# Four graph layers on one core: turning x without TensorE, and the inverse deviation on VectorE

## The diff under test

x is no longer turned by TensorE and copied by ScalarE. For each pair of blocks one VectorE instruction turns all 32x32 squares of the pair (128 x 1024 floats) into a buffer `sq`, and sixteen DMAs, issued by SyncE, move the squares between the four groups of 32 partitions into `xT`. The product reads `xT` as its stationary operand with a stride of 8 elements. For the first pair the sixteen moves are made by four DMAs from HBM ahead of the VectorE instruction. The power on GpSimd is replaced by a seed from the bits and three Newton steps on VectorE: two seed operations and nine small ones per pair, of 8 or 12 columns.

```diff
+def exchange_groups(sp, turned, squares, sem):
+    n = squares.shape[1] // 4
+    for c in range(4):
+        for r in range(4):
+            sp.dma_start(turned[32 * c:32 * (c + 1), r * n:(r + 1) * n],
+                         squares[32 * r:32 * (r + 1), c * n:(c + 1) * n]).then_inc(sem, DMA)
...
-        xT, x1T, xx = sb("p_xT", [P, 2, BLK]), sb("p_x1T", [P, 2, BLK]), sb("p_xx", [P, 4, BLK])
+        xT, x1T, xx = sb("p_xT", [P, 2, 2 * BLK]), sb("p_x1T", [P, 2, BLK]), sb("p_xx", [P, 4, BLK])
...
             for t in range(0, NB + 12, 2):
+                m = t // 2 - 1
+                if m >= 1 and live(m, NB // 2):
+                    sp.wait_ge(squared_x, m)
+                    after(sp, product, 2 * m - 2)
+                    exchange_groups(sp, xT[:, m % 2], sq, xT_in[m % 2])
                 m = t // 2
...
-                q = Turn(0, t - 1, 1 << 16)
-                if q.live(QB):
-                    lo, hi = batch(q)
-                    pool.wait_ge(guarded, q.b + 1)
-                    after(pool, applied, 2 * (q.b - 1), NB)
-                    after(pool, e_applied, q.b - 2)
-                    nc.gpsimd.tensor_tensor(rs[:, q.of(2), lo:hi], guard[:, q.of(2), lo:hi], s["half"][:, lo:hi],
-                                            ALU.pow).then_inc(rooted, 1)
...
-                if t.live(NB):
-                    pe.wait_ge(x_in[t.pair().of(2)], landed(2, t.pair()))
-                    bank_t_left(t)
-                    transpose4(nc, bank_t, x[:, t.of(4)], s["ident"]).then_inc(x_turned, 1)
...
                 if t.live(NB):
-                    pe.wait_ge(x_copied, t.b + 1)
+                    pe.wait_ge(xT_in[t.pair().of(2)], landed(2, t.pair(), 16))
                     after(pe, biased, t.b)
+                    by_row = xT[:, t.pair().of(2)].rearrange("p (i g) -> p g i", g=2 * G)
                     for j in range(G):
-                        i = nc.tensor.matmul(bank_o[:, j, :], xT[:, t.of(2), tile(j)], s["w0"][:, 0, :],
+                        i = nc.tensor.matmul(bank_o[:, j, :], by_row[:, t.of(2) * G + j], s["w0"][:, 0, :],
                                              start=True, stop=True)
...
-                if t.live(NB):
-                    act.wait_ge(x_turned, t.b + 1)
-                    after(act, product, t.b - 1)
-                    nc.scalar.activation(xT[:, t.of(2), :], flat(bank_t), ACT.Copy).then_inc(x_copied, 1)
...
+            def seed(q, lo, hi):
+                dve.wait_ge(guarded, q.b + 1)
+                nc.vector.tensor_scalar(half_bits[:, lo:hi], guard[:, q.of(2), lo:hi].bitcast(I32), 1, None,
+                                        ALU.logical_shift_right).then_inc(halved, 1)
+                dve.wait_ge(halved, q.b + 1)
+                nc.vector.tensor_scalar(root[:, lo:hi].bitcast(I32), half_bits[:, lo:hi], -1, ROOT_SEED,
+                                        ALU.mult, ALU.add).then_inc(seeded, 1)
+
+            def refine(q, lo, hi, i):
+                start, got = (root[:, lo:hi], rs[:, q.of(2), lo:hi]) if i == 2 else (root[:, lo:hi], root[:, lo:hi])
...
+                nc.vector.tensor_tensor(square[:, lo:hi], start, start, ALU.mult).then_inc(squared[i], 1)
+                dve.wait_ge(squared[i], q.b + 1)
+                nc.vector.scalar_tensor_tensor(square[:, lo:hi], square[:, lo:hi], -0.5, guard[:, q.of(2), lo:hi],
+                                               ALU.mult, ALU.mult).then_inc(weighed[i], 1)
+                dve.wait_ge(weighed[i], q.b + 1)
+                nc.vector.scalar_tensor_tensor(got, square[:, lo:hi], 1.5, start, ALU.add, ALU.mult).then_inc(
+                    rooted if i == 2 else refined[i], 1)
...
+                if even and q.live(QB):
+                    refine(q, *batch(q), 0)
                 n = t.back(6)
                 if n.live(NB):
                     residual(2, n)
+                if even and q.live(QB):
+                    refine(q, *batch(q), 1)
...
                 if even and q.live(QB):
                     lo, hi = batch(q)
-                    dve.wait_ge(rooted, q.b + 1)
                     after(dve, applied, 2 * (q.b - 1), NB)
                     after(dve, e_applied, q.b - 2)
+                    refine(q, lo, hi, 2)
+                    dve.wait_ge(rooted, q.b + 1)
                     nc.vector.scalar_tensor_tensor(nm[:, q.of(2), lo:hi], st[:, q.of(2), lo:hi, MEAN_OF], -1.0,
                                                    rs[:, q.of(2), lo:hi], ALU.mult, ALU.mult).then_inc(scaled, 1)
...
                     stats_of(nc, st[:, q.of(2), c:c + G], v[:, n.of(4)]).then_inc(counted, 1)
+                m = t.pair().back(-1)
+                if not even and m.live(NB // 2):
+                    dve.wait_ge(x_in[m.of(2)], landed(2, m))
+                    dve.wait_ge(xT_in[1 - m.of(2)], landed(2, m.back(1), 16))
+                    nc.vector.transpose(sq[:, :].rearrange("p (c i g) -> p c g i", c=4, g=2 * G), x[:, 2 * m.of(2):2 * m.of(2) + 2].rearrange(
+                        "p h j (c k) -> p c (h j) k", c=4)).then_inc(squared_x, 1)
                 n = t.back(5)
                 if n.live(NB):
                     residual(1, n)
...
                     nc.vector.tensor_scalar(guard[:, q.of(2), lo:hi], st[:, q.of(2), lo:hi, SQUARES], 1.0 / H, LN_EPS,
                                             ALU.mult, ALU.add).then_inc(guarded, 1)
+                    seed(q, lo, hi)
```

More of the change, by code:

```diff
@@ L12 @@
 P = 128
+ROOT_SEED = 0x5F3759DF
 H = 128
@@ L127, in tile, with first_squares @@
     return slice(j * P, (j + 1) * P)
+def first_squares(sp, z, table, sem):
+    for c in range(4):
+        sp.dma_start(z[32 * c:32 * (c + 1), :].rearrange("i (g r k) -> i g r k", g=2 * G, r=4),
+                     table[0:2 * BLK, 32 * c:32 * (c + 1)].rearrange("(r i g) k -> i g r k", r=4, i=32, g=2 * G)).then_inc(sem, DMA)
+def exchange_groups(sp, turned, squares, sem):
+    n = squares.shape[1] // 4
+    for c in range(4):
+        for r in range(4):
+            sp.dma_start(turned[32 * c:32 * (c + 1), r * n:(r + 1) * n],
+                         squares[32 * r:32 * (r + 1), c * n:(c + 1) * n]).then_inc(sem, DMA)
 def flat(bank):
@@ L229, in build @@
             ew=sb("edge_weight_cols", [P, EB * G]),
-            ident=sb("ident", [P, P]), eps=sb("eps", [P, 2]), ones=sb("ones", [1, P]), half=sb("minus_half", [P, 32]),
+            ident=sb("ident", [P, P]), eps=sb("eps", [P, 2]), ones=sb("ones", [1, P]),
             w0=sb("w0", [P, 2, H]), wsum=sb("w0_sum", [P, H]), wneg=sb("w0_neg", [P, H]), b0=sb("b0_row", [P, H]),
@@ L254, in build @@
             first = dict(
-                x=eb("p_x", [P, 4, G, H]), xs=eb("p_xs", [P, 2, G, H]), xd=eb("p_xd", [P, 2, G, H]),
+                x=eb("p_x", [P, 4, G, H]), sq=eb("p_sq", [P, 2 * BLK]), xs=eb("p_xs", [P, 2, G, H]), xd=eb("p_xd", [P, 2, G, H]),
                 pen=eb("p_pen", [P, 2, BLK], BF16),
@@ L263, in build @@
                         for m in ("x_in", "xs_in", "xd_in", "pen_in")}
+            arrivals["sq_in"] = [nc.alloc_semaphore(name="nodes01_sq_in")]
             setup(nc, a, tab, s, first, arrivals, ring, EB, NB)
@@ L368, in _ @@
             sp.dma_start(cnt_t[:, :, :], tab["cnt"].rearrange("o (c q p) -> (o q) c p", q=KC, p=P)).then_inc(cnt_in, DMA)
+            first_squares(sp, first["sq"], a["x"], arrivals["sq_in"][0])
             for t in range(2):
@@ L412, in _ @@
             nc.gpsimd.iota(s["node"][:, :, :].rearrange("p (b h) j -> p b (h j)", h=2), pattern=[[2 * BLK, NB // 2], [1, 2 * G]], base=0, channel_multiplier=2 * G)
-            nc.gpsimd.memset(s["half"][:, :], -0.5)
             nc.gpsimd.memset(s["ones3"][:, :], 1.0)
@@ L517, in col @@
             return s["cols"][:, c:c + 1]
-        x, xs, xd, pen = first["x"], first["xs"], first["xd"], first["pen"]
+        x, sq, xs, xd, pen = first["x"], first["sq"], first["xs"], first["xd"], first["pen"]
         v, o = sb("p_v", [P, 4, G, H]), sb("p_o", [P, 4, G, H])
-        xT, x1T, xx = sb("p_xT", [P, 2, BLK]), sb("p_x1T", [P, 2, BLK]), sb("p_xx", [P, 4, BLK])
+        xT, x1T, xx = sb("p_xT", [P, 2, 2 * BLK]), sb("p_x1T", [P, 2, BLK]), sb("p_xx", [P, 4, BLK])
         h1, h2 = sb("p_h1", [P, 2, BLK]), sb("p_h2", [P, 2, BLK])
@@ L530, in nodes01 @@
         guard, rs, nm = sb("p_guard", [P, 2, C]), sb("p_rs", [P, 2, C]), sb("p_nm", [P, 2, C])
+        half_bits, root, square = sb("p_half_bits", [P, C], I32), sb("p_root", [P, C]), sb("p_square", [P, C])
         bank_t, bank_o, bank_l, bank_u, bank_h, bank_r, bank_s, bank_e = (ps(f"p_ps{i}") for i in range(8))
         x_in, xs_in, xd_in, pen_in = (arrivals[m] for m in ("x_in", "xs_in", "xd_in", "pen_in"))
+        sq_in, xT_in, squared_x = arrivals["sq_in"][0], [sem(f"xT_in{i}") for i in range(2)], sem("squared_x")
         saved = [sem(f"saved{i}") for i in range(2)]
@@ L537, in nodes01 @@
         h_saved, e_saved = [sem(f"h_saved{i}") for i in range(2)], [sem(f"e_saved{i}") for i in range(2)]
```

(34 more changed lines are left out.)

## The computation

```python
def _layernorm(x, axis=-1, eps=1e-05):
    m = jnp.mean(x, axis=axis, keepdims=True)
    v = jnp.var(x, axis=axis, keepdims=True)
    return (x - m) / jnp.sqrt(v + eps)
...
# layer 0
diff = x[dst] - x[src]
max_diff = segment_max(diff, dst)            # 0 where a node has no edge
h = jnp.concatenate([x, max_diff], axis=1)
relu(h @ W + b)
...
x = _layernorm(x + layer0(x))
x = _layernorm(x + layer1(x))                # chain of 128x128 products with swish between them
```

## Where the time went without the edit

| what | value |
|---|---|
| time, median of 3 runs | 5647.29 us (5647.25 to 5647.48) |
| the profiled execution's own time | 5648.92 us |
| its span | 5646.9 us |
| busy in the span: PE / DVE / ACT / POOL | 82% / 73% / 66% / 75% |
| busy in 1000 to 1400 us (in the first stage): PE / DVE / ACT / POOL | 396.0 / 258.4 / 301.8 / 310.3 us |
| TensorE clock granted there; DMA share there | 1.00; 0.46 |
| first L725 product of x; last one | 33.0 us; 2023.7 us |
| chain that ended last | the scatters of the final stage |

### One profiled run, no edit

The page is one execution under the profiler, slowest core; times in us unless marked ns, Lnnn a source line. Parts: engine busy times, 40 slices in busy tenths (PEclk is TensorE's granted clock), DMA queues, the critical chain, the costliest instruction groups (busy, mean ns, idle before and its releaser), DMA issues. The chain is left out here.

```text
span 5646.9 us, 87678 instructions
## 1 busy us (share of the span) xinstructions
PE 4616.1 (82%) x20909; PEld 2858.2 (51%) x20909; DVE 4121.9 (73%) x8155; ACT 3747.9 (66%) x9127; POOL 4223.2 (75%) x4898
## 2 busy tenths in 40 slices
PE   6999999999999989999999989999777756662000
PEld 4555555555555544555555467777555534441000
DVE  5666666666666647888888889999888864447776
ACT  4777777777777754545444468888688863446665
POOL 6777777777777758887878557777777767777777
PEclk9999999999999999999999989999855556565555
DMA  4444444444444435555556589999889967775443
GB/s 106 126 123 124 124 124 121 122 123 122 119 119 123 123 109 163 170 169 170 173 172 173 154 294 364 362 364 362 298 287 280 285 216 230 223 234 175 135 135 105
DMA packets 516172, 1058.83 MB, mean 188 GB/s; under 512 B 126478, under 2 KB 195272, under 8 KB 515942
## 3 DMA queue, kind: packets, MB, share of 16 engines
q1 hardware_dynamic: 410582, 905.59, 48.7%
q0 software_dynamic: 100352, 149.23, 11.7%
q10 hardware_dynamic: 5008, 1.60, 0.1%
HBM read 648.47 MB, written 413.07 MB: 188 GB/s over the span
## 5 line engine op out<-in xcount | busy, mean ns | idle before, releaser
L789 ACT ACTIVATE p_s<-p_ps,cols 128x512 f32<-128x512 f32 x588 | 404.0, 687 | 364.4 <-PE p_ps L731 207.6
L651 POOL DMA_INDIRECT home<-edge_row_cols,scatter_cols x392 | 447.3, 1141 | 233.4 <-POOL p_idle L639 155.8
L856 DVE TENSOR_TENSOR p_r<-p_s,p_r 128x512 f32<-128x512 f32 x588 | 403.0, 686 | 241.9 <-ACT p_s L789 212.6
L1119 POOL DMA_INDIRECT ring_rows<-t_rows,home_cols x384 | 475.0, 1237 | 110.6 <-issue 58.5
L147 POOL DMA_INDIRECT ring_rows<-t_rows,home_cols x400 | 397.2, 993 | 146.9 <-issue 117.5
L147 POOL DMA_INDIRECT u_rows<-t_rows,home_cols x392 | 391.3, 998 | 145.8 <-issue 118.2
L154 POOL DMA_INDIRECT out<-u_res,scatter_cols x392 | 405.8, 1035 | 122.1 <-issue 117.2
L644 POOL DMA_INDIRECT p_xd<-in_x,dst_cols x388 | 407.0, 1049 | 105.4 <-issue 79.0
L644 POOL DMA_INDIRECT p_xs<-in_x,src_cols x388 | 379.8, 979 | 116.0 <-issue 64.2
L1108 POOL DMA_INDIRECT home_cols<-home,src_cols x380 | 375.9, 989 | 109.6 <-issue 58.7
L1208 ACT ACTIVATE q_s<-q_ps,cols 128x512 f32<-128x512 f32 x294 | 202.0, 687 | 345.9 <-PE q_ps L1185 310.7
(11 more groups left out here) (301 smaller groups left out, 14280.1 us busy)
## 6 DMA issues: line engine op xcount, KB each, us to landing
p_x<-in_x SPq DMA_DIRECT2D x98, 512.0 KB
t_rows<-p_o SPq DMA_DIRECT2D x98, 512.0 KB, 4.2
hT<-p_r SPq DMA_DIRECT2D x98, 512.0 KB, 8.0
q_hn<-hT SPq DMA_DIRECT2D x98, 512.0 KB
r_h<-hT SPq DMA_DIRECT2D x98, 512.0 KB
r_x<-t_rows SPq DMA_DIRECT2D x98, 512.0 KB
t_rows<-r_y SPq DMA_DIRECT2D x98, 512.0 KB
t_rows<-r_x SPq DMA_DIRECT2D x98, 512.0 KB
```

What stands on the lines that cost most here:

```text
L651: nc.gpsimd.indirect_dma_start(out=tab["home"], out_offset=bass.IndirectOffsetOnAxis(ap=s["scat"][:, k:k + 1], axis=0), in_=s["at"][:, k:k ...
L789: nc.scalar.activation(act_out[i][:, :], flat(bank_r), ACT.Silu, bias=col(LS0 + i)).then_inc(r_act[i], 1)
L856: nc.vector.tensor_tensor(hs[i + 1][:, n.of(4 if i == 2 else 2), :], act_out[i][:, :], hs[i][:, n.of(2), :], ALU.add).then_inc(r_added[i], 1)
L1119: nc.gpsimd.indirect_dma_start(out=rows[:, e % 4, j, :], out_offset=None, in_=tab["t1"], in_offset=bass.IndirectOffsetOnAxis(ap=s["home"][ ...
```

## Forecast, written ahead of the run

TensorE bounded the first stage before; a new loop of 15 us, where 10.4 were, would bind. With 9.4 us for the other step, a pair takes 24.4 instead of 20.4: plus 390 us over 97 pairs. Forecast 6010 us, range 5720 to 6300.

## On the chip

The edit cost 17.4% of the run time.

The changed kernel takes 6628.91 us (median of 8 runs, 6618.91 to 6639.08) where the kernel before took 5647.39 us beside it: a ratio of 1.1739, 95% interval 1.1726 to 1.1752, or 981 us more. The forecast was 6010 us, with 6300 as its upper end: the right side, but the measured rise of 981 us is 2.7 times the 363 us forecast.

The account below looks back on a forecast made before the run.

Parts of the forecast that it names:

- TensorE bounds the first stage: First stage: TensorE busy 396 of 400 us; removing four transposes per block saves 0.43 us each, 84 us in all.
- The loop binds: Statistics, squares, sixteen DMAs, next product of x: 3.4, 1.4, 7.8 and 2.5 us, together 15 where 10.4 were.
- The other step of the pair: The pair's step between products of x outside the new loop: 9.4 us, making 24.4 us per pair instead of 20.4.
- The stride of the weight load could add: Product of x reading xT with a stride: might add time to the forecast; no size given.
- Some of it may come back: First stage: part of the plus 390 us may return as other waits shrink while TensorE stands; no size given.
- VectorE does not bind by itself: First stage: VectorE gains under 4 us per pair, and is busy only 13 of 20 us.
- The other side: DMAs of 32 partitions issue in 0.2 us, exchange hides, removed transposes show: 5580 us; faster by over 0.2% had chance 0.15.

## Review

### Why the prediction had the right side and too small a size

**The main cause** of the 981 us lost is a new serial loop that turning x in this way puts on the stage: the squares of a pair wait behind the statistics of the block ahead of it, sixteen DMAs are issued one after another, and the next product of x waits for them. With the squares turned one VectorE step earlier and SyncE's stores issued ahead of the exchange, and no work taken out, the kernel took 5881 us instead of 6629. So 748 of the 981 us lost are the place of this loop and not its work. Of these, 490 came back with the earlier squares alone, and 257 more with SyncE's order, a wait which the first of these edits had brought up.

**TensorE bounds the first stage: right, to about 1%.** It was busy 396 of 400 us. Its four transposes of x filled 0.43 us per block, and their removal was priced at 84 us. Less came back: in the kernel with the earlier squares, the stores first and contiguous weight loads, a step without a wait took 10.23 us where it had taken 10.42, so about 0.2 us and not 0.43.

**The loop binds, 15 us from the product at its head to the product that waits: right in kind, but the first failed term.** Measured were 18.7 us in the mean. Term by term: from the head product to the end of its statistics 4.3 us passed, not 3.4, as the product itself took 1.94 us and not 1.05; the squares took 2.0 us, not 1.4; the sixteen DMAs took 10.3 us to issue, not 7.8, as each took 0.63 us where nine stores of another shape in the trace of before had taken 0.5; the landing took 2.2, not 2.5. The forecast's own rate, 4.57 us for nine, makes 8.1 us for sixteen and not 7.8. With half the bytes in each DMA the issue of sixteen took 10.0 us again and the kernel 6598 us, so the bytes do not set that term. The 3.7 us missed here are enough by themselves to leave the range: 18.7 and 9.4 make 28.1 us per pair, by the forecast's sum about 6390 us, an estimate, above its upper end of 6300.

**The other step of the pair, 9.4 us: the second failed term.** It measured 11.9. The prediction had carried it over from a TensorE that never stood still and that read contiguous weights. About 0.9 us of the 2.5 is the stride. Most of the rest goes with the clock, which was at 0.50 after the wait: the product took 2.28 us instead of 1.94, the matmul pair behind it 1.92 instead of 1.02, and the four transposes behind that 1.06 instead of 0.60. No run changed the clock alone, so this share is read from one kernel's rows. The missed 2.5 us here and 3.7 in the loop are 6.2 us of 30.6, times 97 pairs some 600 us, which is about the distance from 6010 to 6629.

**"The stride of the weight load could add": priced at nothing, and it costs.** A load of 128 columns went from 192 to 332 ns. With the loop hidden, reading contiguous columns (of other rows of x, so not the layer's result) took 95 us off (5881 to 5787); with SyncE's order still binding it took off nothing that could be measured (6138 and 6129). The Trainium skill, in SBUF — State Buffer, under Door 1: The DMA port swizzle, says that SBUF has 16-byte cachelines and that each access that crosses to a new line pays a penalty. By that rule columns 32 bytes apart all pay, and the trace agrees, with those 332 ns beside 192.

**"Some of it may come back", as other waits shrink: wrong.** The pair took 30.5 us in the mean of the stage, more than the 18.7 and 9.4 that the measured loop and an unchanged other step would have made.

**VectorE does not bind by itself: right for Newton, not for the squares.** The Newton steps alone made the kernel faster, 5603 against 5645 us (0.9902 to 0.9944). They took away VectorE's wait for GpSimd's power, 37.5 us in 400, which the prediction had written off as slack, and with it TensorE's wait of 4.0 us in 400 at the third residual product. The squares delay what stands behind them: with the loop hidden, TensorE waited about 20 us in 400 for a residual that VectorE took up only after 2.03 us of squares. That this wait goes when the squares stand elsewhere in VectorE's list was not tried.

**The other side, DMAs of 32 partitions in 0.2 us each:** they took 0.63.

### What to carry to other kernels

Before work is moved off the engine that binds, draw the loop that the new path closes, from a result through every list worked in order back to the next use, and compare its length with the time between the uses; then start it a step earlier, and look at what the queue holds up behind it. A transfer cut into sixteen DMAs has sixteen issues to pay for, and here halving their bytes saved none of that time. And when the bounding engine will have to wait, price what it runs just after the wait at the lower clock: here 1.92 us for a matmul pair of 1.02.

### What the runs showed of the hardware

- A DMA from SBUF to SBUF of 32 partitions held SyncE's queue 0.59 us (median of 1552), 0.63 with the gap to the next, for 1 KB and for 512 bytes per partition alike. DMAs of 128 partitions held it 0.33 to 0.84 us by their kind.
- VectorE's transpose of the 32x32 squares of 128x1024 float32 into columns 32 bytes apart took 2.03 us. Two plain operations of 512 columns take 1.38.
- A weight load of 128x128 float32 took 332 ns with its columns 32 bytes apart and 192 with contiguous ones; the eight passes of the product took 1.94 and 1.05 us.
- GpSimd's power of 128x12 values takes 2.42 us; the eleven VectorE operations that replace it take about 0.17 us each.
- After TensorE had stood 6.09 us the granted clock was 0.50, the lower level, in the 5 us that followed, and 0.93 in the mean of the 9 us after these; with the earlier squares and the stores first, where TensorE stood 1.2 us at most at a time in 1400 to 1800 us, it was 1.00 there.
